# Graph network kernel: bucket one-hots behind the row splits, ranks behind the sums

**Profile.** The page is one execution under the profiler, slowest core; times in us unless marked ns, Lnnn a source line. Parts: engine busy times, 40 slices in busy tenths (PEclk is TensorE's granted clock), DMA queues, the critical chain, the costliest instruction groups (busy, mean ns, idle before and its releaser), DMA issues.

```text
span 4321.5 us, 97910 instructions
## 1 busy us (share of the span) xinstructions
PE 2606.7 (60%) x29678; PEld 2094.2 (48%) x29678; DVE 3143.5 (73%) x7717; ACT 1352.8 (31%) x4262; POOL 2314.4 (54%) x2253
## 2 busy tenths in 40 slices
PE   5750566666635555666675555656665677555558
PEld 3420455554424555544444555555555555455557
DVE  8989887878967777755545777777777566677776
ACT  7962333333321111133333333333333233111112
POOL 0000567666777777777106555555555244577770
PEclk9985788887555555678876878787778788655558
DMA  6015111113531111244334333323359455211119
GB/s 143 0 46 182 31 23 24 23 23 95 165 109 26 26 26 26 70 160 147 141 144 100 72 68 69 72 68 69 70 67 70 81 174 184 68 26 26 26 26 240
DMA packets 320177, 346.43 MB, mean 80 GB/s; under 512 B 160477, under 2 KB 237424, under 8 KB 319984
## 3 DMA queue, kind: packets, MB, share of 16 engines
q1 hardware_dynamic: 248610, 286.43, 21.0%
q0 software_dynamic: 69120, 58.87, 11.3%
q10 hardware_dynamic: 2382, 0.34, 0.0%
HBM read 208.55 MB, written 149.69 MB: 83 GB/s over the span
## 4 chain that ended last, share of the span: by engine, by line
DVE 30%; issue 23%; PE 18%; POOL 10%; ACT 7%; DVEq 5%; DMA 5%; ACTq 1%; SPq 0%; POOLq 0%
POOL arena L585 5%; POOL edges_by_src L575 5%; DVE arena L1162 4%; PE psum L1420 4%; DVE aggregate L1193 3%; PE psum L1569 3%; DMA arena<-table,arena 3%; ACT arena L668 3%; DVEq L1198 3%; PE psum L1450 3%; DVE arena L1179 2%; PE psum L1535 2%; PE psum L1484 2%; DVE aggregate L1306 2%; PE psum L1523 2%
## 5 line engine op out<-in xcount | busy, mean ns | idle before, releaser
L585 POOL DMA_INDIRECT arena<-table,arena x1176 | 1135.5, 966 | 864.2 <-ACT arena L765 542.9
L1484 PE MATMUL psum<-arena 128*128 128x64 bf16 x14112 | 771.2, 229 | 533.0 <-DVE arena L1182 532.7
L1484 PEld LDWEIGHTS psum<-arena 128*128 128x128 bf16 x14112 | 686.0, 122 | 639.4 <-issue 522.1
L594 POOL DMA_INDIRECT arena<-table_b,arena x592 | 610.1, 1030 | 688.2 <-ACT arena L783 540.2
L1193 DVE TENSOR_TENSOR aggregate<-aggregate,psum 128x256 f32 x1176 | 491.3, 418 | 82.2 <-DVE aggregate L1193 6.9
L575 POOL DMA_INDIRECT edges_by_src<-meta,position x392 | 435.9, 1112 | 141.5 <-issue 125.4
L1162 DVE TENSOR_SCALAR arena<-col,arena 128x512 bf16<-128x512 f16 x1176 | 379.0, 364 | 148.0 <-issue 100.7
L1569 PE MATMUL psum<-arena 128*128 128x64 bf16 x3552 | 164.1, 212 | 409.5 <-DVE arena L1287 409.5
L764 ACT COPY arena<-src_row 128x2 int32 (+1 forms) x588 | 111.9, 190 | 897.0 <-PE psum L1484 880.6
L1569 PEld LDWEIGHTS psum<-arena 128*128 128x128 bf16 x3552 | 144.1, 110 | 439.8 <-issue 419.0
L772 ACT ACTIVATE arena<-psum,minus_big 128x196 bf16<-128x196 f32 x392 | 162.9, 420 | 351.4 <-PE psum L1513 351.4
(11 more groups left out here) (228 smaller groups left out, 5663.9 us busy)
## 6 DMA issues: line engine op xcount, KB each, us to landing
arena<-x_scratch SPq DMA_DIRECT2D x140, 448.0 KB, 4.2
arena<-table_a SPq DMA_DIRECT2D x592, 96.0 KB
x_scratch<-arena SPq DMA_DIRECT2D x84, 448.0 KB, 2.8
table<-aggregate SPq DMA_DIRECT2D x56, 448.0 KB, 2.5
table<-arena SPq DMA_DIRECT2D x56, 448.0 KB, 2.5
arena<-table,arena POOLq DMA_INDIRECT x1176, 2.5
table_a<-arena SPq DMA_DIRECT2D x28, 672.0 KB, 3.2
table_b<-arena SPq DMA_DIRECT2D x28, 448.0 KB, 4.0
```

Source lines behind the costliest of these rows:

```text
L585: nc.gpsimd.indirect_dma_start(out=e_raw[slot][:, j * D:(j + 1) * D], out_offset=None, in_=table[l][:, :], in_offset=bass.IndirectOffsetOn ...
L594: nc.gpsimd.indirect_dma_start(out=q_b[slot][:, j * D:(j + 1) * D], out_offset=None, in_=table_b[:, :], in_offset=bass.IndirectOffsetOnAxi ...
L1484: last = nc.tensor.matmul(p_win[third[slot]][:, j * WD + b * D:j * WD + (b + 1) * D], e_win[third[slot]][:, j * WP + b * P:j * WP + (b + 1 ...
```

**Starting point.**

| what | value |
|---|---|
| time, median of 3 runs | 4327.54 us (4327.3 to 4331.98) |
| profiled execution | 4323.31 us, span 4321.5 us |
| first edge stage, first to last bucket one-hot (L1170) | 453.5 to 1004.5 us, 196 pairs |
| L1170 of one pair to L1170 of the next, inside a turn | 2.41 us (702.20 to 704.61) |
| VectorE busy, 460 to 700 us | 193.22 of 240 us |
| TensorE busy, 460 to 700 us, granted clock | 159.05 of 240 us, 0.84 |
| VectorE waiting for gathered rows (L1179), 480 to 990 us | 2.5 us, 4 times |
| GpSimd gather (L585), shortest, median, longest | 938, 944, 1316 ns |

**Task.**

```python
h = jnp.maximum(_layernorm(x, axis=-1), 0.0)
x = x + _L0_gnn_ref(h, edge_index, L0_gnn_W, L0_gnn_b, L0_gnn_prelu_a)
# inside: norm = dinv[row] * dinv[col]
#         out = segment_sum((h @ W.T)[row] * norm[:, None], col, num_segments=n) + b
#         where(out >= 0, out, prelu_a * out)
```

**Change tried.** In the first edge stage VectorE issues the bucket one-hots of a pair after its window one-hots and row splits, ahead of the fold; before, they were first. TensorE issues the rank of a pair after its sums; before, ahead of them.

```diff
@@ turn_of (VectorE)
                         if not (final and s == RING - 1):
+                            window_one_hots(t * RING + s + 1, (s + 1) % RING)
+                            split_rows(t * RING + s + 1, (s + 1) % RING, t + (s + 1) // RING)
                             if l == L0:
                                 bucket_hots(t * RING + s + 1, (s + 1) % RING)
-                            window_one_hots(t * RING + s + 1, (s + 1) % RING)
-                            split_rows(t * RING + s + 1, (s + 1) % RING, t + (s + 1) // RING)
                         fold(t * RING + s, s, starts)
@@ ahead of the first turn (VectorE)
+                window_one_hots(0, 0)
+                split_rows(0, 0, 0)
                 if l == L0:
                     bucket_hots(0, 0)
-                window_one_hots(0, 0)
-                split_rows(0, 0, 0)
@@ TensorE
-                        pipeline(pe, HALF_PAIRS, RING, [(0, rank(half)), (0, window_sums_of(half))])
+                        pipeline(pe, HALF_PAIRS, RING, [(0, window_sums_of(half)), (0, rank(half))])
```

**After the run.** Run time went up by 1.8%.

| | before | after |
|---|---|---|
| median | 4329.76 us (4 runs, 4327.3 to 4334.31) | 4405.72 us (4 runs, 4402.18 to 4415.64) |
| ratio | | 1.0178, 95% interval 1.0159 to 1.0197 |
| span of the profiled execution | 4321.5 us | 4413.8 us |
| first to last bucket one-hot (L1170) | 453.5 to 1004.5, 551.0 us | 455.2 to 1092.3, 637.1 us |

The change costs 76 us, 1.8%. The profiled execution of after is its slowest run (4415.64 us), so the spans differ by 92 us. Of these, 86 us lie in the first edge stage. No instruction was added on any engine; the stage got longer mainly because VectorE waits more.

What follows compares the result with a forecast made beforehand. The prediction took VectorE to set the pace where the change acts. Late spans of 1.6 us a turn over 28 turns gave 45 us, cut for slack to plus 33 us: 4361 us, range 4329 to 4390 us.

Steps and rivals of the forecast that it cites:

- what sets the pace of the stage: First edge stage: VectorE sets the pace, 2.41 us a pair plus 64.4 us of register loads in 25 stops.
- the reordering of its own work as free: VectorE's pair: moving the bucket one-hots within it adds or removes no instruction and leaves its sum as it is.
- about 1.6 us of slack: Gather of pair k+3 before the change: rows there at 5.67 us, wanted at 7.23 us, 1.56 us of slack.
- two late spans of three pairs a turn: Each turn of seven pairs holds two spans late for rows, together 1.6 us a turn, 28 turns, 45 us.
- The first was put at 1.3 us late: First span of a turn: TensorE slow, sums 1.46 us instead of 0.89, rank slower by about 0.45, about 1.3 us late.
- The second was put at 0.3 us late: Span of three pairs: rank ends 1.87 us later, at 2.26 us; rows land at 7.54 us, 0.3 us too late.
- slack that the stop at the head of a turn was to give: First pairs of a turn: the register-load stop gives them slack, which lowers the forecast from 45 to plus 33 us.

**Why the direction was right and the size too small.**

The main cause: the rank of a pair moved behind its sums, and the gather of the pair three later hangs on that rank through ScalarE's order. With the sums put ahead of the rank alone the kernel took 4418.42 us against 4331.39; with the whole change but the indices written one pair earlier it took 4333.81 us. The cost is neither one of the orders on TensorE nor one of the order on VectorE in themselves. It is the lead of the gather, which fell short: VectorE waited 69.3 us for rows in 590 us of the stage, and 2.5 us in 510 us before. The kernel before, with both old orders but the indices one pair later, lost 109 us (4440.61 us) with the same waits.

Point by point:

- The forecast took VectorE as what sets the pace of the stage, and the reordering of its own work as free. With both new orders and the longer lead this held: a turn of seven pairs took 19.91 us, before 19.87. Alone, with TensorE's old order, VectorE's half cost 41 us (4372.49 us), only 2.7 us in 500 of it by longer waits at the splits.
- The forecast gave the gather about 1.6 us of slack and let it lose 1.9. This was the right chain: split, sums, rank, indices, gather, and the split of the pair three later. The trace shows each link of it, and it closes at a split as foreseen.
- The forecast had two late spans of three pairs a turn, 28 turns. This held: two places in the turn grew, by 1.6 and 1.3 us. The growth of a turn times 28, 3.10 x 28 = 87 us, is that of the stage (86 us).
- The step that failed is the length of these spans. The first was put at 1.3 us late, and its three places took 2.45 + 2.50 + 4.09 = 9.04 us against 7.34 before, so it was 1.7 us late. The second was put at 0.3 us late, with TensorE at full clock. Its places took 2.55 + 2.60 + 3.70 = 8.85 us against 7.36, so it was 1.5 us late. Together that is 3.2 us a turn where 1.6 were forecast.

Link by link, the forecast against the mean of 26 turns of the kernel after (us):

| link | forecast, first / second span | first span | second span |
|---|---|---|---|
| split to sums | 0.67 / 0.67 | 0.70 | 0.73 |
| sums and rank | 2.61 / 1.59 | 2.44 | 2.15 |
| rank to indices | 1.21 / 1.21 | 1.21 | 1.21 |
| indices to first gather | 0.33 / 0.33 | 0.80 | 0.80 |
| first gather to split | 3.74 / 3.74 | 3.85 | 3.91 |
| whole span | 8.56 / 7.54 | 9.01 | 8.80 |

- The largest mis-sized term is the start of the gather. It was taken from a place where GpSimd was still in another gather (0.33 us after the indices). On the late chain GpSimd always stood waiting, and it started 0.80 us after them, in all 52 spans. That is 0.94 us a turn, 26 us in 28 turns. It could be read before: at the span behind the head of a turn the kernel before shows 0.80 us as well.
- The second term is TensorE's clock in the second span: 2.15 us of sums and rank instead of 1.59, 16 us in 28 turns. This is a feedback that the forecast missed. The wait at the end of the first span leaves TensorE idle, 2.64 us in the turn at 710 us, and the sums after it took 1.46 us where those before had 0.92. This happened in full in 15 of the 26 turns; in 7 the sums came after 2.0 to 2.9 us of idle time too and ran at the full clock. With the same orders but no wait for rows (indices one pair earlier) it happened in full in none of 26. The granted clock in the stage fell from 0.83 to 0.69. The Trainium skill, in "TensorE: Matmul & The Clock Gate", section "Part 1: The HAM clock gate (the "warmup" mystery)", says that the throttled clock is the default and that activity releases it; the 15 turns agree with this.
- Last, the sum came to 45 us and 12 us were then taken off for slack that the stop at the head of a turn was to give. No run shows this term: the first place of a turn shrank by 0.08 us, 2 us in 28 turns.

What stays open: how much of the cost would be left if TensorE kept its clock. No run held the clock up. The nearest rows are the 7 turns whose second span opened at the full clock: it lasted 7.8 to 7.9 us in four of them and 8.5 to 9.5 us in three, against 7.34 us before, and 9.08 us on average in the 15 slow turns. Also open is what the greater part of the 41 us of VectorE's half alone comes from: folds that wait for sums and longer window one-hots are about 21 of each 34 us that it lost.

**What to carry to other kernels.**

Before two pieces of work on one engine are exchanged, look for what hangs on the one that moves back, over all engines and over the loop's lag: here an index copy that an in-order engine issued behind the rank's reader decided when a gather three steps later could start. Compare the chain's length with the lag times the pace; a slack of 1.6 us against a move of 1.9 us was visible before. If it closes, every engine on the chain will stand waiting for the one ahead. So take each link from a place where its engine was waiting (0.80 us for the start of a gather, not 0.33), and count what the first wait does to the clock. Then try a longer lag: with ScalarE reading the rank three pairs behind the indices instead of two, the time was back at 4333.81 us against 4331.39.

**What the runs showed of the hardware.**

GpSimd starts a gather later when it has been waiting for the indices. In the kernel after, the indices were written at 714.14 and at 723.05 us, and the gathers started at 714.95 and 723.85, 0.81 and 0.80 us later. Two places in the kernel before:

```profile
479.86 0.20 ACT L765 COPY arena<-window_key 128x2 f32 x1
480.86 0.94 POOL L585 DMA_INDIRECT arena<-table,arena  x1 [2.96 <-ACT arena L765]
...
703.88 0.94 POOL L585 DMA_INDIRECT arena<-table,arena  x1 [0.30 <-issue]
704.60 0.20 ACT L765 COPY arena<-window_key 128x2 f32 x1
705.13 0.94 POOL L585 DMA_INDIRECT arena<-table,arena  x1 [0.30 <-ACT arena L765]
```

At the first, GpSimd had been idle, and the gather started 0.80 us after the indices (480.06). At the second, the indices were written at 704.80, while GpSimd was still in a gather that ended at 704.82, and the next started 0.33 us later. Over 26 turns of the kernel before, the start came 0.80 us behind the indices at the first span of a turn, and 0.32 to 0.50 us at the second.

A window one-hot and a gather seem to hold each other up. Timeline of the run with the whole change and the indices one pair earlier:

```profile
701.14 0.94 POOL L585 DMA_INDIRECT arena<-table,arena  x1 [0.30 <-issue]
701.83 0.64 DVE L1162 TENSOR_SCALAR arena<-col,arena 128x512 bf16<-128x512 f16 x2
702.38 0.33 DVE L1179 TENSOR_TENSOR arena<-arena 128x128 f32<-128x128 f32 x1
702.39 0.94 POOL L585 DMA_INDIRECT arena<-table,arena  x1 [0.30 <-issue]
...
704.32 0.64 DVE L1162 TENSOR_SCALAR arena<-col,arena 128x512 bf16<-128x512 f16 x2
704.88 0.33 DVE L1179 TENSOR_TENSOR arena<-arena 128x128 f32<-128x128 f32 x1
704.89 0.94 POOL L585 DMA_INDIRECT arena<-table,arena  x1 [0.30 <-issue]
```

At these two pairs the split starts 0.01 us ahead of a gather, at 2.50 us a pair: two gathers of 0.94 + 0.30 us each, where VectorE alone would need 2.41. The second one-hot seems to wait for the end of a gather (702.08) and to end 0.3 us later. The Trainium skill, in "SBUF — State Buffer", section "Who interferes with whom", says that VectorE and GpSimd share one pair of ports and that an operation of VectorE in a two-port mode and one of GpSimd block each other fully, whichever comes second. The trace is in line with it, but no run here isolated it. It is small here: the window one-hots have a mean of 369 ns in this run and 354 ns in the kernel before, and the time of the kernel did not change.
